# A new order for the tail of one block and the head of the next, and a bias row added by POOL

**Trace summary.** The page is one execution under the profiler, slowest core; times in us unless marked ns, Lnnn a source line. Parts: engine busy times, 40 slices in busy tenths (PEclk is TensorE's granted clock), DMA queues, the critical chain, the costliest instruction groups (busy, mean ns, idle before and its releaser), DMA issues.

```text
span 1198.7 us, 18970 instructions
## 1 busy us (share of the span) xinstructions
PE 1016.0 (85%) x6667; PEld 676.2 (56%) x6669; DVE 739.9 (62%) x1639; ACT 524.4 (44%) x883; POOL 315.5 (26%) x623
## 2 busy tenths in 40 slices
PE   7399999999999788887989699843647978999988
PEld 4278888888887433333556379642314534656566
DVE  6965454454546678767555624587796765783753
ACT  3332222222243776666445331424753644544643
POOL 4024343443436465335432400010313100000000
PEclk9599999999999799899999888985767989999998
DMA  5301112111350000000000300020000000000000
GB/s 147 62 14 46 46 42 50 39 47 45 112 173 1 1 3 3 2 2 3 3 3 3 124 1 1 1 53 0 2 2 1 3 1 0 1 10 2 9 9 9
DMA packets 63068, 32.26 MB, mean 27 GB/s; under 512 B 47696, under 2 KB 61664, under 8 KB 62736
## 3 DMA queue, kind: packets, MB, share of 16 engines
q1 hardware_dynamic: 62992, 31.27, 9.7%
HBM read 29.81 MB, written 1.05 MB: 26 GB/s over the span
## 4 chain that ended last, share of the span: by engine, by line
PE 70%; DVE 20%; ACT 4%; issue 3%; POOL 2%; DMA 1%; POOLq 0%; DVEq 0%; SPq 0%; ACTq 0%
PE bank L796 16%; PE bank L822 8%; PE bank L931 4%; PE bank L1414 3%; PE bank L1220 3%; PE bank L1046 3%; PE bank L1014 2%; PE bank L1435 2%; PE bank L976 2%; PE bank L1149 2%; DVE mx L2417 2%; PE bank L1200 2%; PE bank L1253 1%; PE bank L1030 1%; DVE mxc L2417 1%
## 5 line engine op out<-in xcount | busy, mean ns | idle before, releaser
L2417 DVE TENSOR_REDUCE mx<-bank 128x2 f32<-128x512 f32 (+1 forms) x176 | 117.6, 688 | 72.9 <-PE bank L1149 35.7
L1829 ACT ACTIVATE prob<-bank 128x512 f32<-128x512 f32 x176 | 102.9, 597 | 83.2 <-PE bank L1200 55.0
L1597 ACT ACTIVATE hhi<-hh 128x512 fp32r<-128x512 f32 x72 | 45.5, 632 | 156.3 <-DVE hh L2253 143.1
L2249 DVE TENSOR_TENSOR hu<-bank,sg 128x512 f32<-128x512 f32 x64 | 44.3, 692 | 92.1 <-PE bank L796 92.1
L796 PE MATMUL bank<-xh,wh 128*128 128x512 f32 x288 | 91.4, 398 | 0.3 <-DVE hh L2253 0.3
L796 PE MATMUL bank<-xh,wl 128*128 128x512 f32 x288 | 90.3, 394 | 0.0
L796 PE MATMUL bank<-xlo,wh 128*128 128x512 f32 x288 | 90.2, 394 | 0.0
L2241 DVE TENSOR_TENSOR hlo<-hh,hhi 128x512 fp32r<-128x512 f32 x72 | 57.0, 792 | 50.3 <-ACT hhi L1597 50.3
L2851 POOL TENSOR_TENSOR wl<-wraw,wh 128x512 fp32r<-128x512 f32 x72 | 81.3, 1129 | 13.3 <-POOL wh L2848 13.3
L1675 ACT ACTIVATE sg<-bank 128x512 f32<-128x512 f32 x72 | 43.0, 597 | 64.0 <-PE bank L796 64.0
L2848 POOL CAST wh<-wraw 128x512 fp32r<-128x512 f32 x72 | 37.1, 515 | 101.1 <-issue 51.4
(11 more groups left out here) (486 smaller groups left out, 2261.3 us busy)
## 6 DMA issues: line engine op xcount, KB each, us to landing
wraw<-in_L_ffn_wg_dram SPq DMA_DIRECT2D x64, 64.0 KB, 2.2
wraw<-in_L_ffn_wu_dram SPq DMA_DIRECT2D x64, 64.0 KB, 2.4
wraw<-in_L_ffn_wd_dram SPq DMA_DIRECT2D x32, 128.0 KB, 2.5
l_raw<-in_L_ffn_w_dram SPq DMA_DIRECT2D x2, 1024.0 KB, 6.8
mun<-in_L_ffn_mu_dram SPq DMA_DIRECT2D x1, 2048.0 KB, 7.8
xs<-in_x_dram SPq DMA_DIRECT2D x2, 512.0 KB, 4.6
w1s<-in_L_ffn_W_dram SPq DMA_DIRECT2D x2, 512.0 KB, 8.2
stage<-in_L_ffn_W_in_base_dram SPq DMA_DIRECT2D x1, 1024.0 KB, 8.0
```

What stands on the lines that cost most here:

```text
L1597: return act.activation(dst, src, ACT.Copy, scale=scale)
L1829: act.activation(t.prob[k][:, :], bank[3 + n % 2][:, :], ACT.Exp).then_inc(S("probs"), 1)
L2249: tt(hu[k % 2][:, :], bank[4 + (n + 1) % 4][:, :], sg[k % 2][:, :], ALU.mult).then_inc(once("up_used"), 1)
L2417: V.reduce_max(out_, bank[n % 3][:, :].rearrange("p (h t) -> p h t", h=heads), AX, negate=True)\
```

**Starting point.**

| what | before |
|---|---|
| time, median of 3 runs (lowest to highest) | 1202.95 us (1202.57 to 1203.54) |
| profiled execution, and its span | 1200.49 us, 1198.7 us |
| busy share of the span: TensorE, VectorE, ScalarE, POOL | 85%, 62%, 44%, 26% |
| share of the chain that ended last: TensorE, VectorE, ScalarE, POOL | 70%, 20%, 4%, 2% |
| mean granted clock of TensorE | 0.913 |

**Task.**

```python
# L1_ffn:  gate = silu(h @ W_in.T + mod * (h @ A) @ B);  x += g * (gate * (h @ W_up.T)) @ W_down.T
# L2_xattn: x += g * (0.6 * sigmoid(si + sj + b) + 0.4 * layernorm(x))
# L2_ffn, w1 is 1024 x 256 and w2 256 x 1024, both ternary:
def _L2_ffn_ref(x, w1, b1, ln_g, ln_b, w2, b2):        # x is layer-normed
    h = jax.nn.silu(bitlinear158(x, w1, b1))           # act_quant(rms_norm(x)) @ weight_quant(w1).T + b1
    h = jax.nn.gelu(h, approximate=False)
    h = layer_norm(h, ln_g, ln_b)
    return bitlinear158(h, w2, b2)
# L3_xattn: softmax attention on layernorm(x);  L3_ffn: mu_n = mu / ||mu|| over d, used in its logits
```

**Modification.** The squared slots are made by POOL after the last gate and up products, in the room of the weights used by these, and TensorE takes their products after the last down products. The orders of the three engines in the tail of the block are new: the first half's norm, mean and quantising are put between other gate and up products, its hidden rows are shifted and rounded ahead of the second half's norm, and the slots are spread and scaled at the end. In the second half, ScalarE scales the up products out of the bank (`l2_scaled`) and POOL adds the bias row, which VectorE did in one instruction each (`l2_pre`).

```diff
@@ -440,7 +442,11 @@
         top[0] = after_c
         q1 = sb("q1", [P, T0, D], BF16)
         top[0] = after_c
-        mu2 = sb("mu2", [P, DC, SLOTS])
+        mu2 = []
+        for cc, place in enumerate((at_win_high, at_wup_high)):
+            top[0] = place
+            mu2.append(sb(f"mu2{cc}", [P, SLOTS]))
+        top[0] = at_q2
         at_atT = top[0]
         atT = sb("atT", [P, DC, TOKENS])
         top[0] = at_atT
...
@@ -1530,26 +1536,21 @@
             gate_and_up(1, 0)
             for i in range(T0):
                 down(0, i)
-            for f in range(1, F1 // P):
+            for f in range(1, F1 // P - 1):
                 gate_and_up(1, f)
-                if f == 1:
-                    slot_products()
-                if f == 4:
-                    turn_inputs(0)
-                if f == 5:
-                    turn_slot_parts()
-                    l2_up(0, 0)
-                    l2_up(0, 1)
-                if f == 6:
-                    spread_slots(0)
-                    l2_up(0, 2)
-                    l2_up(0, 3)
-            spread_slots(1)
+            turn_inputs(0)
+            l2_up(0, 0)
+            l2_up(0, 1)
+            gate_and_up(1, F1 // P - 1)
+            l2_up(0, 2)
+            l2_up(0, 3)
             for i in range(T0):
                 down(1, i)
-                if i < 2:
-                    spread_slots(2 + i)
+            slot_products()
             l2_last(0)
+            turn_slot_parts()
+            for ch in range(4):
+                spread_slots(ch)
             pe.wait_ge(S("ffn_out"), 2 * T0)
             pe.wait_ge(S("mu_normed"), 4)
 
@@ -1891,6 +1892,8 @@
                             if (sl, k) == (-3, 7):
                                 l2_inputs_turned(1)
                                 for i in range(T0):
+                                    l2_scaled(1, i)
+                                for i in range(T0):
                                     l2_silu(1, i)
                             if (sl, k) == (-2, 6):
                                 for i in range(T0):
@@ -1971,9 +1974,19 @@
                 act.wait_ge(S("q1T_ps"), h + 1)
                 copy(q1T[:, :, :], of_l2(h, 0)[1][:, :].rearrange("p (c t) -> p c t", c=DC)).then_inc(S("q1T"), 1)
 
+            def l2_scaled(h, i):
+
+                for hf in range(2):
+                    act.wait_ge(S("l2_up"), 8 * h + 2 * i + hf + 1)
+                    act.activation(h2[:, i, hf * 512:(hf + 1) * 512], of_l2(h, 1 + 2 * i + hf)[0][:, :], ACT.Identity,
+                                   scale=l2v[:, 24 + i:25 + i]).then_inc(S("l2_pre"), 1)
+
             def l2_silu(h, i):
 
-                act.wait_ge(S("l2_pre"), 8 * h + 2 * i + 2)
+                if h == 0:
+                    act.wait_ge(S("l2_pre"), 2 * i + 2)
+                else:
+                    act.wait_ge(once("l2_biased"), i + 1)
                 act.activation(h2[:, i, :], h2[:, i, :], ACT.Silu).then_inc(S("l2_silu"), 1)
 
             def l2_gelu(h, i):
@@ -2002,32 +2015,32 @@
                 gate_silu(0, f)
             gate_silu(1, 0)
             gate_silu(1, 1)
+            gate_silu(1, 2)
             l2_normed(0)
-            gate_silu(1, 2)
+            gate_silu(1, 3)
             l2_centred(0)
-            gate_silu(1, 3)
+            gate_silu(1, 4)
+            gate_silu(1, 5)
             l2_first_quantised(0)
-            gate_silu(1, 4)
+            gate_silu(1, 6)
             l2_inputs_turned(0)
-            gate_silu(1, 5)
-            act.wait_ge(S("mu_partsT_ps"), 1)
-            copy(cmT[:, :], bankb[7][0:96, 0:P]).then_inc(S("mu_partsT"), 1)
             l2_silu(0, 0)
             l2_silu(0, 1)
-            gate_silu(1, 6)
+            gate_silu(1, 7)
             l2_silu(0, 2)
             l2_silu(0, 3)
-            gate_silu(1, 7)
             for i in range(T0):
                 l2_gelu(0, i)
-            l2_normed(1)
             for i in range(T0):
                 l2_square(0, i)
             for i in range(T0):
                 l2_second_quantised(0, i)
-            l2_centred(1)
             for i in range(T0):
                 l2_hidden_turned(0, i)
+            l2_normed(1)
+            act.wait_ge(S("mu_partsT_ps"), 1)
+            copy(cmT[:, :], bankb[7][0:96, 0:P]).then_inc(S("mu_partsT"), 1)
+            l2_centred(1)
 
             attention("C")
             for b in range(B):
@@ -2530,9 +2543,6 @@
                             elif (sl, k) == (STANDING["C"]["after", LAST["l3x", b]] + 1, 4):
                                 add_projected(b)
                         if stream == "C":
-                            if (sl, k) == (-3, 7):
-                                for i in range(T0):
-                                    l2_pre(1, i)
                             if (sl, k) == (-1, 7):
                                 for i in range(T0):
                                     l2_stats(1, i)
@@ -2644,6 +2654,9 @@
                 step(ts(l2v[:, 16:20], mv[:, :, 0], -1.0, None, ALU.mult),
                      ts(ve[:, :], mv[:, :, 1], 1.0 + 1e-5, 1e-5 * 1e-5, ALU.mult, ALU.add))
                 dve.sem_inc(S("l2_mean"), 1)
+
+            def l2_mean_scale():
+
                 rsqrt(step, rs[:, :], ve[:, :])
 
             def l2_scales(largest, dq, c, k):
@@ -2727,39 +2740,37 @@
                 add_down(0, i)
             l2_norm(0)
             hidden(1, 1)
+            hidden(1, 2)
             l2_mean(0)
-            hidden(1, 2)
+            hidden(1, 3)
+            l2_mean_scale()
+            hidden(1, 4)
             l2_round_inputs(0)
-            hidden(1, 3)
-            hidden(1, 4)
-            slot_norms()
+            hidden(1, 5)
+            hidden(1, 6)
             l2_pre(0, 0)
             l2_pre(0, 1)
-            hidden(1, 5)
+            hidden(1, 7)
             l2_pre(0, 2)
             l2_pre(0, 3)
-            hidden(1, 6)
-            scale_slots(0)
-            hidden(1, 7)
-            scale_slots(1)
-            l2_stats(0, 0)
-            l2_stats(0, 1)
             add_down(1, 0)
-            scale_slots(2)
-            l2_stats(0, 2)
-            l2_stats(0, 3)
+            for i in tiles:
+                l2_stats(0, i)
             add_down(1, 1)
-            scale_slots(3)
             l2_norm2(0)
+            l2_shift(0)
+            l2_round_hidden(0)
             add_down(1, 2)
             add_down(1, 3)
             l2_norm(1)
-            l2_shift(0)
-            l2_round_hidden(0)
-            l2_mean(1)
+            slot_norms()
             l2_add(0)
             stats_of(step, 0.25, range(T0))
             dve.sem_inc(S("ln_x"), 1)
+            l2_mean(1)
+            l2_mean_scale()
+            for ch in range(4):
+                scale_slots(ch)
             l2_round_inputs(1)
             attention(step, "C")
             dve.wait_ge(once("late_loads"), 7 * 16)
@@ -2995,6 +3006,10 @@
                         keys(ahead)
                     if stream == "C" and sl == -3:
                         l2_bias(1)
+                        for i in range(T0):
+                            pool.wait_ge(S("l2_pre"), 2 * T0 + 2 * i + 2)
+                            G.tensor_tensor(h2[:, i, :], h2[:, i, :], rowsF["L2_ffn_b1"][:, :], ALU.add)\
+                                .then_inc(once("l2_biased"), 1)
                     if stream == "A" and 1 <= sl <= 4:
                         if sl == 1:
                             pool.wait_ge(once("prepared"), 1)
@@ -3013,10 +3028,6 @@
             G.tensor_copy(bm_parts[:, :], bm[:, :]).then_inc(once("bm_rounded"), 1)
             end_loop(3 + 4)
             step = Steps(pool, S("pool_step_b"))
-            pool.wait_ge(once("mu_loaded"), 16)
-            step(G.tensor_tensor(mu2[:, :, :], mun[:, :, :], mun[:, :, :], ALU.mult))
-            pool.sem_inc(S("mu_squares"), 1)
-
             def l2_bias(h):
 
                 rows = xs[:, T0 * h:T0 * h + T0, :]
@@ -3027,7 +3038,12 @@
                 pool.sem_inc(S("l2_bias"), 1)
 
             l2_bias(0)
+            pool.wait_ge(once("mu_loaded"), 16)
+            pool.wait_ge(S("ffn_up"), 2 * F1 // P)
+            step(*[G.tensor_tensor(mu2[cc][:, :], mun[:, cc, :], mun[:, cc, :], ALU.mult) for cc in range(DC)])
+            pool.sem_inc(S("mu_squares"), 1)
             pool.wait_ge(S("ffn_down"), T0 * HALVES)
+            pool.wait_ge(S("mu_products"), 1)
             step(G.memset(b2s[:, 0:D], 0.0), G.memset(b2s[:, D:D + 1], 1.0))
             pool.sem_inc(once("b2s_cleared"), 1)
             step(G.memset(vstc[:, :, :, :], 0.0))
```

More of the change, by code:

```diff
@@ L407, in flamingo @@
         top[0] = after_hT
+        at_win_high = top[0]
         win_high = sb("win_high", [P, DC, F1], FR)
@@ L410, in flamingo @@
         sgf = [sb(f"sgf{k}", [P, 512]) for k in range(2)]
+        at_wup_high = top[0]
         wup_high = sb("wup_high", [P, DC, F1], FR)
@@ L1444, in slot_products @@
                     for cc in range(DC):
```

(2 more changed lines are left out.)

**Outcome.** The kernel now needs 0.78% less time.

The kernel became faster: 1194.03 us (median of 20 runs, 1189.66 to 1202.13) against 1203.36 us (median of 20, 1198.98 to 1209.58). The ratio is 0.9922 with a 95% interval of 0.9905 to 0.9939, 9.3 us. The profiled execution took 1189.66 us, the shortest of the 20, with a span of 1187.6 us against 1198.7; so the two traces lie 11.1 us apart, a little more than the medians.

A forecast was written before the change was run, and what follows sets the result against it. Bound by one serial chain across TensorE, VectorE and ScalarE, not one engine's throughput. Rounding about 10 us earlier, less about 5 us for POOL adds, plus some 2 us back, leaves about 7 us: 1195.5 us, range 1187 to 1201.5.

The forecast's parts named there:

- 3 us given back by the second half: Second half: serial POOL adds cost about 5 us against before; VectorE, its first maxima done early, wins some 2 us back.
- the new order: Block's tail: last down products begin about 14 us earlier, hidden-row shift 24 us earlier, second half's rounding about 10 us earlier.
- the four slot scalings: On VectorE between second half's mean and rounding: 1.21 us each, serial with their spreads, about 7.5 us in all.
- the cost: Second half, chain to the SiLU: four serial POOL adds, about 2.4 us each, cost about 5 us against before.
- the refund: Second half: VectorE, whose first maxima are done early, wins some 2 us back.

**Why the prediction was right in its time and missed one of the two gains.**

The forecast of 1195.5 us, faster, was 1.5 us above the measured 1194.03. Its account was a gain of 10 us from the order of the block and 3 us given back by the second half. Measured, three things make up the difference, and one of them, nearly as large as the new order itself, was not in the account at all.

**The missed term: about 7 us come from the squares' old place, not from the block.** The prediction had no term for moving the squares of the slots from the time before the first gate product to the end of the block. But before, POOL read the slots for 8.94 us from 673.56, and VectorE's subtraction that makes the low part of the gate's factor B (`bm`), two inputs in SBUF, was held until POOL was done: 7.92 us instead of 1.22, on the chain to the first gate product. With the squares put behind that moment and nothing else changed, the kernel before went from 1201.51 to 1196.42 us, and the stretch from POOL's cast to the first product from 26.84 to 19.96 us. With the squares made once more at the old place, the kernel after lost its whole gain (1203.71 us): that stretch grew from 20.02 to 27.09 us, and the cause of the rest, which lies ahead of it, is open. Of the collision the Trainium skill says as much under "SBUF — State Buffer", section "SBUF: two separate sides": a VectorE instruction with two SBUF inputs and a GpSimd instruction that reads SBUF exclude each other for the whole instruction of whoever comes first. The traces agree, in both directions: VectorE's subtraction took 7.92 us behind POOL, and POOL's squares, begun inside an earlier subtraction of VectorE, took 8.94 us and 7.02 us alone. The row could have been seen beforehand: 7.92 us for 1024 elements, directly behind 2.28 us for 2048, on the chain.

**The new order: right in kind, somewhat oversized.** The step was that the last down products begin 14 us earlier, the shift of the hidden rows 24 us earlier, and the second half's rounding, after the norm, the slot norms and the four slot scalings have been paid, 10 us earlier. Counted from the first gate product, the down products came 12.9 us earlier (73.7 us behind it instead of 86.5), the shift 22.2 us (86.5 instead of 108.66), and the rounding 8.1 us (141.55 instead of 149.68). So the two missing microseconds lie ahead of the shift: from the shift to the rounding 14.0 us came to stand in between (55.0 instead of 41.0), as the step had it with 24 less 10. The slot scalings took 7.0 us, from 817.57 to 824.57, where 7.5 were put. The three other traces with the new order have 142.2 to 142.3 us from the first gate product to the rounding, and the kernel before with later squares 148.18, so the order is worth 6 to 8 us; 1.5 us of the 8.1 came with the old order too. The medians say the same: the kernel before with later squares took 1196.42 us, and the new order with the bias left on VectorE, which adds to it the order alone, with the squares at their new place, 1189.97 us, 6.4 less.

**ScalarE and POOL in the second half: the cost was right, the refund did not come.** The step was that four POOL adds in series delay the last SiLU by 5 us and VectorE wins 2 back, since its first maxima are done early. From the rounding to the last SiLU it was 18.21 us instead of 14.13, 4.1 more; to the statistics 31.36 instead of 26.85, 4.5 more. Nothing was won back: VectorE's maxima of the first group were done at 843.4 us, but it is POOL that splits them into bfloat16 parts, and POOL's queue had the adds until 844.86 and then the parts of the next queries and keys, so that it came to the maxima at 849.15. The chain goes through exactly that queue, to the second statistics. With the scaling and the bias back on VectorE and all else as after, the kernel took 1189.97 us, 4 us less, and that stretch was 27.51 us.

So the outcome in the profiled pair, 11.1 us, is 6.8 for the squares moved off VectorE's subtraction, 8.1 in the stretch of the order, less 4.5 for the bias on POOL, and 0.7 of drift elsewhere. That the forecast came so close is in part luck: the missed gain of 6.8 us stood against an order oversized by 2 us or more, a refund of 2 us that did not come, and medians that lie 9.3 us apart where the profiled pair lies 11.1.

**What to carry to other kernels.**

When a change moves work on POOL, look in the trace at what VectorE does beside it at the old time and at the new one: an instruction far longer than its size asks for, with both inputs in SBUF, while POOL reads SBUF, is a wait that no list of semaphores names. Put POOL's long reads where VectorE works out of PSUM; the same squares at 756 us, beside VectorE's reads of the banks, held up nothing (its four scalings took 2.72 us, as before). Look, too, at what stands in a queue behind the work that it is given: VectorE's scaling and bias given to ScalarE and POOL in series cost about 4 us here, as POOL's queue had the parts of the maxima behind the adds, and the chain needed them.

**What the runs showed of the hardware that was not expected.**

Where both inputs of VectorE lie in SBUF, POOL and VectorE took turns by the instruction: with POOL's squares made early once more, but in eight pieces of 512 elements, two subtractions of VectorE and six of its products of 64 elements were held up one after another, the products from 0.21 us to about 1 us each. The total delay was nearly the same as behind one instruction of 4096 (26.87 and 27.09 us from POOL's cast to the first gate product, 20.02 without early squares). Which VectorE instruction is hit hung on fractions of a microsecond: with the squares made once more at the old place, POOL's start 0.06 us ahead of a subtraction made that one 9.11 us long, while in the kernel before the same subtraction had started 0.22 us ahead of POOL and took 2.28 us.
